# Two split subtractions of VectorE move later in its turn (four-layer graph network, one core)

## The chip, the core and the metric

The kernel runs on one core of a Trainium2 chip. TensorE (PE) multiplies matrices into PSUM; VectorE (DVE), ScalarE (ACT) and GpSimd (POOL) each run their own instruction stream; SyncE (SP) and POOL issue the DMAs. The engines meet through semaphores. Time is the device time of one execution in microseconds, and the figure to beat is the median of three executions, 5715.32 us (5713.85 to 5719.56).

## The reference, cut to what matters

Four graph layers over 3125 nodes with 16 features and 103125 edges, sorted by destination, each followed by a residual and a layer norm:

```
edge_index = jnp.stack([src, dst])
x = _layernorm(x + _L0_gnn_ref(x, edge_index, W1, b1, W2, b2))                       # two graph convolutions
x = _layernorm(x + _L1_gnn_ref(x, edge_attr_16, Ws, Wa, weight, w_comp, src, dst, edge_type_90))
x = _layernorm(x + _L2_gnn_ref(x, edge_index, edge_weight, weight, self_loop_weight))
x = _layernorm(x + _L3_gnn_ref(x, edge_attr_16, W_msg, b_msg, W_attn, b_attn, src, dst))
# what the lookup passes compute, for the first layer:
out = jax.ops.segment_sum(norm[:, None] * h[row], col, num_segments=num_nodes)
# the relational layer L1:
msg = jnp.einsum('ei,eio->eo', h_src, W_rel[rel_type]) * e
h_out = jax.ops.segment_sum(msg, dst, num_segments=n_nodes)
```

So three layers need, for each edge, the row of its source node (a lookup in a table of 3125 rows), and then a sum of these rows over the edges of each destination. L1 multiplies each row by one of 90 small matrices on the way.

## The kernel before, in words

The edges lie as 125 partitions by 825 columns and are worked through in 55 turns of 15 columns. A float32 value goes through TensorE exactly enough when it is cut into three bf16 parts: the high part, then the rounded rest, then the rest of that. ACT makes the bf16 copies, DVE makes the two subtractions between them. These cuts are the "split".

**A lookup pass** (`te_pass` for DVE and PE, `te_empty` for ACT, `te_gather` for POOL, `key_rows` for SP) runs three times: l0a, l0b, l2. In one turn T:

- ACT makes the one-hot matrices of turn T+2 from a row of keys that SP has loaded (`source_onehots`, L721 and L725), then copies the high part of turn T (`hi`), its rest after the first subtraction (`mid`) and after the second (`lo`).
- PE multiplies the one-hots of turn T with the table, in five sets of up to two columns (L1681); behind set j it sums group j of block T-3 (L1691), one-hot matrices of the destinations, which SP loads back from DRAM (`S_dram`, L464), times the split values.
- DVE multiplies each set by a mask (L1016) and reduces it (L1021) to nine looked-up columns. Between them stand the two subtractions for the turn before: `rest1` (L1035, needs `hi`) and `rest2` (L1039, needs `mid`).
- POOL gathers the other six columns by indirect DMA.

ACT copies `lo` only after `rest2`, and starts the next one-hots behind it. SP's queue is in order too: key row (which waits for the one-hots), six stores of split edge features in l0b, then `S_dram`, then the next feature load.

**The pass l0b** carries a second job along: it cuts the edge features, which the last layer needs, into three bf16 parts, a piece in each turn. ACT's copies are `feature_part` 0, 1 and 2, DVE's subtractions are `feature_rest` (L1044 for the first, which needs ACT's copy 0, and L1047 for the second, which needs copy 1), and SP stores the parts to `ef_parts` (L479). In l0a and l2 these functions emit nothing.

**The relational layer** (`l1_pass`, `l1_empty`, `l1_gather`, `l1_rows`) has the same 55 turns with three lookup sets (DVE: L1108, L1112) and eight sets of relation weights times values (L1123, L1128) that belong to the turn before. DVE ends a turn with `attend` (L1137); ACT copies the high part of its values, and DVE's `rest1` (L1145) and `rest2` (L1149) for that copy come in the next turn. A turn of this layer begins by loading a register from a schedule (`turn_at`, a TENSOR_LOAD at L384), the ring position of the values that the two subtractions read; then come `scalars` (L1132) and the sets. Two turns make one round of a hardware loop, which ends at L1186.

Each engine runs its instructions in the order in which the code issues them; no scheduler reorders them.

Of the kernel before, what the change touches and what calls it, by code (L numbers as in the profile page):

```python
# [152 lines left out]
def build(nc, x, src_pc, dst_pc, dst_next_pc, src_flat, dst_flat, dst_prev_flat, group_ends, ef_pc, efT, type_pc,  # L153
          weight_pc, W1, b1, W2, b2, Ws, WaT, VT, wcompT, l2w, slw, Wmsg, bmsg, Wattn, battn, out):
    ctx = ExitStack()
    with ctx:
# [532 lines left out]
        def _(act):  # L689
# [19 lines left out]
            def te_empty(p):  # L709
# [28 lines left out]
                def turn(it, par, half, stage=True):  # L738
                    if stage:
                        source_onehots(it + 2, par)  # L740
                    if not (isinstance(it, int) and it == 0):
                        feature_part(it - 1, 1 - par, 2, f_s2, it, f_rest, f_c2)
                    feature_part(it, par, 0, f_in[par], half * 16 + 16, f_x, f_c0, half)
                    act.wait_ge(t_dma[par], half * (16 * ND) + landed(n, par, 0))
                    if p == "l2":
                        act.wait_ge(t_weigh, it + 1)
                    else:
                        act.wait_ge(t_red, it * SETS + (n * TURNS + 2) * SETS)
                    copy(value_part(it, 0), tring[par]).then_inc(t_hi, 1)
                    if stage:  # L750
                        stage_turn(it + 2, par)
                    feature_part(it, par, 1, f_s1, it + 1, f_rest, f_c1)
                    act.wait_ge(t_r1, it + (n * TURNS + 3))
                    copy(value_part(it, 1), rest).then_inc(t_mid, 1)
                    act.wait_ge(t_r2, it + (n * TURNS + 1))
                    copy(value_part(it, 2), rest).then_inc(t_lo, 1)

# [156 lines left out]
        def _(dve):  # L914
# [84 lines left out]
            def te_pass(p):  # L999
# [47 lines left out]
                        v.tensor_tensor(f_rest[par], f_rest[par], f_parts[par][1], ALU.subtract).then_inc(f_s2, 1)  # L1047

                def turn(it, par, half_before, before=True, ahead=True):
                    if before:  # L1050
                        feature_rest(it - 1, 1 - par, True)
                    if before and p == "l2":
                        weigh(it - 1, 1 - par, half_before)
                    mult(it, par, 0)
                    mult(it, par, 1)
                    reduce(it, par, 0)
                    if before:
                        rest1(it - 1, 1 - par)
                    mult(it, par, 2)
                    reduce(it, par, 1)  # L1060
                    mult(it, par, 3)
                    reduce(it, par, 2)
                    if ahead:
                        find(it + 1, 1 - par)
                    if before:
                        rest2(it - 1)
                        feature_rest(it - 1, 1 - par, False)
                    mult(it, par, 4)
                    reduce(it, par, 3)
                    reduce(it, par, 4)  # L1070

                find(0, 0)
                turn(0, 0, None, before=False)
# [2 lines left out]
                    turn(it * 2 + 2, 0, it)  # L1076
                turn(TURNS - 2, 1, TURNS // 2 - 1)
                turn(TURNS - 1, 0, TURNS // 2 - 1, ahead=False)
                feature_rest(TURNS - 1, 0, True)
                if p == "l2":  # L1080
                    weigh(TURNS - 1, 0, TURNS // 2)
                rest1(TURNS - 1, 0)
                rest2(TURNS - 1)
                feature_rest(TURNS - 1, 0, False)
                dve.wait_ge(t_acc, n + 1)
# [2 lines left out]
            def l1_pass():  # L1088
# [62 lines left out]
                def turn(it, par, look=True, weigh=True, split=True, ahead=True, first=False):  # L1151
                    if split:
                        at = turn_at(DVE, it - 2)
                        rest1(it - 2, par, at)
                    if weigh:
                        scalars(it - 1, 1 - par)
                    order = []
# [6 lines left out]
                    for n, one in enumerate(order + [None]):  # L1164
# [2 lines left out]
                        if behind is not None:  # L1167
                            (reduce if behind[0] == "look" else w_reduce)(*((it, par) if behind[0] == "look" else (it - 1, 1 - par)), behind[1])
                        behind = one
                        if n == 3 and split:  # L1170
                            rest2(it - 2, at)
                        if n == 2 and look:
                            relations(it, par, not first)
                        if n == 6 and ahead:
                            find(it + 1, 1 - par)
                    if len(order) < 4 and split:
                        rest2(it - 2, at)
                    if len(order) < 7 and ahead:
                        find(it + 1, 1 - par)
# [724 lines left out]
```

## Time and profile before

| what | value |
|---|---|
| median of three executions | 5715.32 us |
| the profiled execution, and the span of its instructions | 5724.02 us, 5721.9 us |
| l0a, l0b, L1, l2 (steady stretches) | 487.7, 603.0, 844.3, 488.0 us |
| busy share of the span: PE, DVE, ACT, POOL | 77%, 75%, 51%, 56% |
| granted TensorE clock, mean of the span | 0.899 |

The profiled execution is 8.7 us above the median, and 2.1 us of it lie outside the span of its instructions. The rows further down give times in microseconds from the span's start. A row of the timeline has the start, the length, the engine, the source line, the operation, what it writes and reads, the shape and the number of instructions, and in brackets how long the engine sat idle before it and what ended that. "q" behind an engine's name is its sequencer, which loads registers, waits for semaphores and issues DMAs. All copies of ACT are made by one helper and so carry one line, L690; they are told apart by their shapes.

### The profile page before, as it was taken

How to read it: one execution, taken by the hardware profiler on the slowest of the kernel's cores; microseconds unless marked ns; L12 is line 12 of the kernel's file. 1: busy time of each engine (PE TensorE's matmuls, PEld its weight loads, DVE VectorE, ACT ScalarE, POOL GpSimd, SP SyncE). 2: the span in 40 equal slices, each digit the busy share in tenths (PEclk: the TensorE clock that was granted, in tenths of full speed). 3: DMA queues.
4: the chain of work that ended last, by engine and by line, in shares of the span. 5: the costliest groups of instructions: out<-in, count | busy, mean ns of one | idle time of the engine just before them, and what ended most of it. 6: DMA issues, size and time to landing. Idle time of an engine off the chain costs nothing. (4 is left out here: it accounts for less than half of the span.)

```text
span 5721.9 us, 126440 instructions
## 1 busy us (share of the span) xinstructions
PE 4415.7 (77%) x29811; PEld 3179.5 (56%) x29812; DVE 4318.5 (75%) x7320; ACT 2936.8 (51%) x6356; POOL 3207.5 (56%) x2486
## 2 busy tenths in 40 slices
PE   1258876777658888857886688888887999999994
PEld 0246654565536666636664666777666455555552
DVE  4856653555469999966664788888888899999998
ACT  1446643566423333316663067777776555555552
POOL 0157763666557776727774277777770444444442
PEclk8589996888769888869997899999999999999997
DMA  3433332444423333323342133443442222222220
GB/s 115 165 73 88 93 88 58 116 115 117 115 61 79 79 79 80 82 59 78 89 93 73 42 77 77 77 77 78 77 76 59 67 66 65 66 66 66 65 65 25
DMA packets 386172, 455.76 MB, mean 80 GB/s; under 512 B 150616, under 2 KB 318314, under 8 KB 386001
## 3 DMA queue, kind: packets, MB, share of 16 engines
q1 hardware_dynamic: 315926, 435.08, 27.2%
q0 software_dynamic: 68640, 19.90, 5.2%
q8 instruction: 25, 0.41, 0.0%
q10 hardware_dynamic: 1560, 0.18, 0.0%
q14 instruction: 21, 0.17, 0.0%
HBM read 400.43 MB, written 52.05 MB: 79 GB/s over the span
## 5 line engine op out<-in xcount | busy, mean ns | idle before, releaser
L644 POOL DMA_INDIRECT work<-table,work x990 | 1210.3, 1223 | 686.0 <-issue 370.3
L1681 PE MATMUL bank<-msplit,work 125*128 125x208 bf16 x8910 | 1029.1, 270 | 104.6 <-DVE wide L1016 39.8
L629 POOL DMA_INDIRECT ring<-table,stage x660 | 798.1, 1209 | 407.7 <-issue 267.8
L1681 PEld LDWEIGHTS bank<-msplit,work 125*128 125x128 bf16 x8910 | 814.9, 104 | 158.8 <-ACT work L725 40.3
L666 POOL DMA_INDIRECT wide<-x_table,wide x495 | 611.4, 1235 | 321.1 <-issue 136.4
L690 ACT ACTIVATE wide<-wide 125x240 f32 (+2 forms) x715 | 313.1, 447 | 814.3 <-DVE wide L1039 371.6
L1457 DVE TENSOR_TENSOR_SCAN work<-work,carry,bank 128x375 f32<-128x375 f32 x600 | 563.0, 981 | 197.4 <-issue 141.5
L686 POOL TENSOR_TENSOR work<-work 125x768 f32<-125x768 f32 x200 | 364.4, 1822 | 595.6 <-ACT work L902 595.6
L1691 PE MATMUL bank<-wide 125*128 x2700 | 409.2, 199 | 345.0 <-issue 253.4
L1016 DVE TENSOR_TENSOR wide<-bank,work 125x416 f32<-125x416 f32 (+1 forms) x825 | 444.5, 543 | 276.5 <-PE bank L1681 270.0
L1691 PEld LDWEIGHTS bank<-wide 125*128 125x128 bf16 x2700 | 261.5, 99 | 589.7 <-issue 522.0
L1851 PE MATMUL bank<-work 125*125 125x512 f32 x1200 | 549.4, 594 | 0.0
L721 ACT ACTIVATE work<-work,lows 125x1125 bf16<-125x1125 bf16 x330 | 388.3, 1225 | 135.8 <-DMA work<-key_dram 126.2
L1800 PE MATMUL bank<-work 125*125 125x256 f32 x1800 | 439.0, 378 | 0.0
L1021 DVE TENSOR_REDUCE work<-wide 125x32 f32<-125x416 f32 (+1 forms) x825 | 425.5, 532 | 0.0
L1623 PE MATMUL bank<-work,wide 90*128 90x256 bf16 x2475 | 380.3, 299 | 33.6 <-DVE wide L1123 32.4
L1783 PE MATMUL bank<-ident,work 125*128 125x125 f32 x1800 | 251.5, 276 | 198.5 <-DVE work L1457 197.2
L690 ACT ACTIVATE work<-bank 125x512 f32<-125x512 f32 x600 | 261.9, 489 | 258.4 <-PE bank L1792 258.4
L1510 DVE TENSOR_TENSOR work<-bank,wide 125x1536 f32<-125x1536 f32 x200 | 350.6, 1753 | 55.9 <-issue 51.7
L725 ACT ACTIVATE work<-work,one_col 125x1125 bf16<-125x1125 bf16 x330 | 388.7, 1226 | 5.4
L1783 PEld LDWEIGHTS bank<-ident,work 125*128 125x128 f32 x1800 | 190.4, 143 | 298.4 <-issue 296.7
L902 ACT ACTIVATE work<-work 125x768 f32<-125x768 f32 x200 | 168.8, 844 | 364.7 <-DVE work L1517 364.7
(259 smaller groups left out, 8544.9 us busy)
## 6 DMA issues: line engine op xcount, KB each, us to landing
wide<-S_dram SPq DMA_DIRECT2D x240, 480.0 KB, 3.5
work<-pen_dram SPq DMA_DIRECT2D x300, 187.5 KB
work<-key_dram SPq DMA_DIRECT2D x165, 281.2 KB, 3.9
work<-in_dst_flat SPq DMA_DIRECT2D x200, 183.1 KB
work<-ef_parts SPq DMA_DIRECT2D x500, 72.5 KB
S_dram<-work SPq DMA_DIRECT2D x60, 480.0 KB, 2.5
wide<-rel_dram SPq DMA_DIRECT2D x55, 468.8 KB
ef_parts<-wide SPq DMA_DIRECT2D x330, 58.6 KB
```

The costliest lines, as they stand in the source:

```text
L629: pool.indirect_dma_start(out=ring[:, k, 0:width], out_offset=None, in_=source, in_offset=bass.IndirectOffsetOnAxis(ap=stage[:, k:k + 1].b ...
L644: pool.indirect_dma_start(out=tring[par][:, NT + k, :], out_offset=None, in_=source, in_offset=bass.IndirectOffsetOnAxis(ap=tstage[par][:, ...
L666: pool.indirect_dma_start(out=tring1[par][:, NT1 + k, :], out_offset=None, in_=x_table, in_offset=bass.IndirectOffsetOnAxis(ap=tstage1[par ...
L690: copy = lambda o, i: nc.scalar.activation(o, i, ACT.Copy)
L1016: v.tensor_tensor(picked[j][:, 0:n_of], source, mask[par][:, 2 * j:2 * j + n_of, :].unsqueeze(2).to_broadcast([P, n_of, F, TH]), ALU.mult) ...
L1021: ins = v.tensor_reduce(tring[par][:, 2 * j:2 * j + n_of, :], picked[j][:, 0:n_of], X, ALU.add)
L1457: ins = v.tensor_tensor_scan(run_max[sl][:, half, :], rows[sl], bank[:, 2 + half, 0:GE], carry[:, half, ds(g, 1)], ALU.add, ALU.max)
L1681: ins = mm(bank[:, j % 4, c * 256:c * 256 + UW], oh[par][:, m, (2 * j + c) * P:(2 * j + c) * P + 128], parts[:, q, m, :, :].rearrange("p f ...
L1691: ins = mm(acc[:, ds(tile * AW, 3 * F)], Sb[slot][0:P, j * G + k, :], V[:, ds(group * G + k, 1), :, :].rearrange("p c q f -> p (c q f)"), ...
L1783: ins = nc.tensor.transpose(bank[:, 2 + half, k * P:(k + 1) * P], e2[sl][:, k, half * 128:(half + 1) * 128], idn)
L1800: ins = mm(bank[0:P, 6 + sl, 0:FF], SE[sl][:, k, :], run_maxT[sl][:, k, :], start=(k == 0), stop=(k == G - 1))
L1851: ins = mm(bank[0:P, 5 + sl, :], SB[sl][:, k, :], EP[sl][:, k, :, :].rearrange("p i w -> p (i w)"), start=(k == 0), stop=(k == G - 1))
```

## The change

Four groups of edits, all in the order of instructions; no instruction is added or taken away and no shape is changed.

1. In the lookup passes DVE's first feature subtraction moves from the start of the turn to a place between the second reduction and the fourth mask product.
2. The second feature subtraction moves from behind `rest2` to the end of the turn.
3. ACT's middle feature copy moves behind the `mid` copy of the values. Edits 1 to 3 have an effect in l0b alone.
4. In the relational layer `rest1` moves from the start of the turn to behind the first reduction, and `rest2` from behind the fourth entry of the turn's list to behind the sixth.

```diff
--- before.py
+++ after.py
@@ -749,9 +749,9 @@
                     copy(value_part(it, 0), tring[par]).then_inc(t_hi, 1)
                     if stage:
                         stage_turn(it + 2, par)
-                    feature_part(it, par, 1, f_s1, it + 1, f_rest, f_c1)
                     act.wait_ge(t_r1, it + (n * TURNS + 3))
                     copy(value_part(it, 1), rest).then_inc(t_mid, 1)
+                    feature_part(it, par, 1, f_s1, it + 1, f_rest, f_c1)
                     act.wait_ge(t_r2, it + (n * TURNS + 1))
                     copy(value_part(it, 2), rest).then_inc(t_lo, 1)
 
@@ -1047,8 +1047,6 @@
                         v.tensor_tensor(f_rest[par], f_rest[par], f_parts[par][1], ALU.subtract).then_inc(f_s2, 1)
 
                 def turn(it, par, half_before, before=True, ahead=True):
-                    if before:
-                        feature_rest(it - 1, 1 - par, True)
                     if before and p == "l2":
                         weigh(it - 1, 1 - par, half_before)
                     mult(it, par, 0)
@@ -1058,16 +1056,19 @@
                         rest1(it - 1, 1 - par)
                     mult(it, par, 2)
                     reduce(it, par, 1)
+                    if before:
+                        feature_rest(it - 1, 1 - par, True)
                     mult(it, par, 3)
                     reduce(it, par, 2)
                     if ahead:
                         find(it + 1, 1 - par)
                     if before:
                         rest2(it - 1)
-                        feature_rest(it - 1, 1 - par, False)
                     mult(it, par, 4)
                     reduce(it, par, 3)
                     reduce(it, par, 4)
+                    if before:
+                        feature_rest(it - 1, 1 - par, False)
 
                 find(0, 0)
                 turn(0, 0, None, before=False)
@@ -1076,10 +1077,10 @@
                     turn(it * 2 + 2, 0, it)
                 turn(TURNS - 2, 1, TURNS // 2 - 1)
                 turn(TURNS - 1, 0, TURNS // 2 - 1, ahead=False)
-                feature_rest(TURNS - 1, 0, True)
                 if p == "l2":
                     weigh(TURNS - 1, 0, TURNS // 2)
                 rest1(TURNS - 1, 0)
+                feature_rest(TURNS - 1, 0, True)
                 rest2(TURNS - 1)
                 feature_rest(TURNS - 1, 0, False)
                 dve.wait_ge(t_acc, n + 1)
@@ -1151,7 +1152,6 @@
                 def turn(it, par, look=True, weigh=True, split=True, ahead=True, first=False):
                     if split:
                         at = turn_at(DVE, it - 2)
-                        rest1(it - 2, par, at)
                     if weigh:
                         scalars(it - 1, 1 - par)
                     order = []
@@ -1167,13 +1167,17 @@
                         if behind is not None:
                             (reduce if behind[0] == "look" else w_reduce)(*((it, par) if behind[0] == "look" else (it - 1, 1 - par)), behind[1])
                         behind = one
-                        if n == 3 and split:
+                        if n == 1 and split:
+                            rest1(it - 2, par, at)
+                        if n == 5 and split:
                             rest2(it - 2, at)
                         if n == 2 and look:
                             relations(it, par, not first)
                         if n == 6 and ahead:
                             find(it + 1, 1 - par)
-                    if len(order) < 4 and split:
+                    if len(order) < 1 and split:
+                        rest1(it - 2, par, at)
+                    if len(order) < 5 and split:
                         rest2(it - 2, at)
                     if len(order) < 7 and ahead:
                         find(it + 1, 1 - par)
```

VectorE in one turn of l0b, before. L1016 is the mask product (with `t_mask` the first of the turn), L1035 and L1039 are `rest1` and `rest2`, L1044 and L1047 the two feature subtractions; `f_c0` and `f_c1` come from ACT's feature copies, `t_hi` and `t_mid` from its value copies:

```order
L1044 TENSOR_TENSOR wide<-wide 125x240 [waits f_c0]
...
L1016 TENSOR_TENSOR wide<-bank,work 125x416 [waits t_mask]
...
L1035 ISA [waits t_lo,t_hi]
L1035 TENSOR_TENSOR wide<-work,wide 125x240
...
L1039 ISA [waits t_mid]
L1039 TENSOR_TENSOR wide<-wide 125x240
L1047 TENSOR_TENSOR wide<-wide 125x240 [waits f_c1]
...
L1016 TENSOR_TENSOR wide<-bank,work 125x208 [waits t_red,t_te]
```

VectorE in the same turn of l0b, now (these lines keep their numbers):

```order
L1016 TENSOR_TENSOR wide<-bank,work 125x416 [waits t_mask]
...
L1035 ISA [waits t_lo,t_hi]
L1035 TENSOR_TENSOR wide<-work,wide 125x240
...
L1044 TENSOR_TENSOR wide<-wide 125x240 [waits f_c0]
...
L1039 ISA [waits t_mid]
L1039 TENSOR_TENSOR wide<-wide 125x240
...
L1016 TENSOR_TENSOR wide<-bank,work 125x208 [waits t_red,t_te]
...
L1047 TENSOR_TENSOR wide<-wide 125x240 [waits f_c1]
```

The wait for `f_c0` no longer stands ahead of the turn's mask products but behind three of them, and the second subtraction no longer stands between `rest2` and the last mask product.

ScalarE in one turn of l0b, the piece of the difference: 125x15x16 with `t_r1` is the `mid` copy, 125x240 with `f_s1` the middle feature copy, 125x15x16 with `t_r2` the `lo` copy:

```order
 L690 ACTIVATE wide<-work 125x15x16 [waits t_red,t_dma0]
 L690 ACTIVATE work<-src_i 125x6
+L690 ACTIVATE wide<-wide 125x15x16 [waits t_r1]
 L690 ACTIVATE wide<-wide 125x240 [waits f_s1]
-L690 ACTIVATE wide<-wide 125x15x16 [waits t_r1]
 L690 ACTIVATE wide<-wide 125x15x16 [waits t_r2]
```

The copy that needs `rest1` now comes ahead of the copy that needs the first feature subtraction, as DVE makes them.

VectorE at the start of a turn of the relational layer, before. L1137 is `attend` of the turn before, L1145 `rest1`, L1132 `scalars`, L1108 and L1112 the first lookup product and its reduction, L1123 the first weight product:

```order
L1137 TENSOR_TENSOR wide<-wide 125x15x16 [waits u_msum]
L384 ISA
L384 TENSOR_LOAD wide
L1145 ISA [waits u_lo,u_hi]
L1145 TENSOR_TENSOR wide<-wide 125x480
...
L1132 ISA [waits u_x]
L1132 TENSOR_TENSOR wide<-wide,per_edge 125x15
L1103 ISA
L1108 TENSOR_TENSOR wide<-bank,wide 125x442 [waits u_mask,u_red,u_te]
```

The same place now (these lines stand one number later, as a line was added above them):

```order
L1138 TENSOR_TENSOR wide<-wide 125x15x16 [waits u_msum]
L384 ISA
L384 TENSOR_LOAD wide
L1132 REGISTER_ALU
L1133 ISA [waits u_x]
L1133 TENSOR_TENSOR wide<-wide,per_edge 125x15
L1104 ISA
L1109 TENSOR_TENSOR wide<-bank,wide 125x442 [waits u_mask,u_red,u_te]
...
L1113 TENSOR_REDUCE wide<-wide 125x34 [waits u_pick]
L1146 ISA [waits u_lo,u_hi]
L1146 TENSOR_TENSOR wide<-wide 125x480
```

The wait for `u_hi` now stands behind `scalars`, two products and a reduction; the register load stays at the start of the turn.

## Rows read from the trace of the kernel before

**Rows 1.** Stages l0a, l0b, relational: busy per engine, granted clock, DMA share, GB/s.

```profile
343.80:831.50 487.70, 409.21 (x3645) 318.66 (x3645) 303.82 (x699) 309.89 (x423) 386.54 (x318) 0.98 0.38 89
945.90:1548.90 603.00, 451.59 (x3651) 361.89 (x3651) 335.61 (x811) 361.50 (x588) 393.88 (x318) 0.83 0.47 115
1665.70:2510.00 844.30, 684.25 (x5124) 509.09 (x5122) 788.42 (x1504) 295.64 (x471) 579.84 (x470) 0.89 0.32 77
```

**Rows 2.** Waits of DVE in l0b: us in total, times, longest.

```profile
DVE wide L1044 <- ACT wide L690: 229.4, 52, 4.7
```

**Rows 3.** Line L1044: length in ns (min/median/max), first and last start.

```profile
L1044 DVE TENSOR_TENSOR wide<-wide x55: 397/408/410, 945.9 to 1547.4; 125x240 f32<-125x240 f32 x55
```

**Rows 4.** Timeline of l0b, all engines, 998 to 1024 us.

```profile
998.34 2.35 ACT L725 ACTIVATE work<-work,one_col 125x1125 bf16<-125x1125 bf16 x2
...
1003.13 0.40 DVE L1035 TENSOR_TENSOR wide<-work,wide 125x240 f32<-125x240 f32 x1
...
1005.09 0.38 SPq L464 DMA_DIRECT2D wide<-S_dram  x1
...
1005.62 0.40 DVE L1039 TENSOR_TENSOR wide<-wide 125x240 f32<-125x240 f32 x1
...
1006.46 2.34 ACT L721 ACTIVATE work<-work,lows 125x1125 bf16<-125x1125 bf16 x2
...
1010.67 0.49 PE L1691 MATMUL bank<-wide 125*128 x3 [0.38 <-DMA wide<-S_dram]
...
1011.68 0.39 ACT L690 ACTIVATE wide<-work 125x240 f32 x1
...
1015.52 1.25 PE L1681 MATMUL bank<-msplit,work 125*128 125x208 bf16 x12
...
1016.81 0.59 DVE L1016 TENSOR_TENSOR wide<-bank,work 125x416 f32<-125x416 f32 x1 [0.98 <-PE bank L1681]
...
1018.00 0.40 DVE L1039 TENSOR_TENSOR wide<-wide 125x240 f32<-125x240 f32 x1
...
1021.43 2.35 ACT L725 ACTIVATE work<-work,one_col 125x1125 bf16<-125x1125 bf16 x2
```

**Rows 5.** Timeline of l0b, all engines, 1112 to 1130 us.

```profile
1112.69 2.35 ACT L725 ACTIVATE work<-work,one_col 125x1125 bf16<-125x1125 bf16 x2
...
1124.00 0.47 PE L1691 MATMUL bank<-wide 125*128 x3 [0.91 <-DMA wide<-S_dram]
...
1127.82 1.24 PE L1681 MATMUL bank<-msplit,work 125*128 125x208 bf16 x12
```

**Rows 6.** Line L721 in l0b: ACT's idle time ahead of it, us, times.

```profile
  PE bank L1681: 7.2, 11
```

**Rows 7.** Waits of DVE in the relational layer, 1680 to 2500 us.

```profile
DVE wide L1145 <- ACT wide L690: 50.9, 53, 1.0
```

**Rows 8.** Timeline of the relational layer, 2008.5 to 2027 us.

```profile
2008.80 0.41 DVE L1137 TENSOR_TENSOR wide<-wide 125x240 f32<-125x240 f32 x1
...
2010.85 0.61 DVE L1108 TENSOR_TENSOR wide<-bank,wide 125x442 f32<-125x442 f32 x1
...
2022.32 1.21 POOL L666 DMA_INDIRECT wide<-x_table,wide  x1 [2.15 <-ACT wide L690]
...
2024.17 1.47 PE L1623 MATMUL bank<-work,wide 90*128 90x256 bf16 x12
2024.43 0.41 DVE L1137 TENSOR_TENSOR wide<-wide 125x240 f32<-125x240 f32 x1
...
2025.82 0.66 DVE L1145 TENSOR_TENSOR wide<-wide 125x480 f32<-125x480 f32 x1 [0.98 <-ACT wide L690]
...
2026.48 0.61 DVE L1108 TENSOR_TENSOR wide<-bank,wide 125x442 f32<-125x442 f32 x1
```

**Rows 9.** Line L384 on DVE's sequencer, windows 2008 to 2010.5 and 2024 to 2026.

```profile
L384 DVEq TENSOR_LOAD <-wide x1: 315/315/315, 2009.3 to 2009.3; - x1
...
L384 DVEq TENSOR_LOAD <-wide x1: 306/306/306, 2024.5 to 2024.5; - x1
```

## The prediction, written before the result was known

> **What bounds the kernel now.** I read the windows of the stages first, then DVE's waits in the two stages that the change touches, then the timelines there. The windows [rows 1] show that l0b takes 603.0 us for the same 55 turns that take 487.7 us in l0a, and that the relational layer takes 844.3 us, 788.4 of them with DVE busy. A turn of l0b takes 11.14 us: line L1044 runs once in a turn, 55 times from 945.9 to 1547.4 us, so 601.5/54 [rows 3].
>
> In l0b DVE waits 229.4 us in 52 turns, 4.4 us in each, for ACT's feature copy [rows 2]. That is a large row, and the change moves exactly this wait. But it is idle time, and what it is worth is decided by whatever else arrives as late. Two loops run through the turn.
>
> The first is ACT's: one-hots, feature copies, `hi`, then DVE up to `rest2`, then `lo`, then the next one-hots. It closes in one turn.
>
> The second runs through SP and closes in two turns. Finished one-hots let SP issue the key row, the six feature stores and then `S_dram`; when that has landed PE starts the first sum group and its sets 1 to 3; set 3 lets DVE make its mask product, the reduction and `rest2`; ACT's `lo` and one-hots follow. One pair of turns shows it whole [rows 4]: one-hots end at 998.34 + 2.35 = 1000.69; `S_dram` is issued at 1005.09 (4.40 later); the sum group starts at 1010.67, released by that DMA (5.58); set 3 ends at 15.52 + 1.25 = 1016.77 (6.10); DVE's product starts at 1016.81 after 0.98 us of waiting for it (0.04); `rest2` at 1018.00 (1.19); the one-hots end at 1023.78 (5.78). Sum 23.09 us for two turns, 11.55 for one. So in this pair the DMA and PE set the time, and DVE stood waiting for PE although its turn had begun with a wait for ACT.
>
> In the relational layer DVE is the bound, and its only steady wait is `rest1` for ACT's `hi`: 50.9 us in 53 turns, 0.96 each [rows 7].
>
> **Edits 1 to 3, l0b.** No instruction or DMA is added. What the ACT loop would be without the wait at the start: one-hots start at 1006.46, `hi` ends at 1011.68 + 0.39 = 1012.07, 5.61 later; from `rest1` to `rest2` it is 1005.62 - 1003.13 = 2.49 where PE is not late; the moved subtraction adds at most its own 0.41 [rows 3]; from `rest2` to the next one-hots 1006.46 - 1005.62 = 0.84; 0.05 for a semaphore. Sum 9.40 us a turn [rows 4]. Of the 11.14 this loop no longer needs 1.74.
>
> The SP loop is untouched by the edits: its DVE part begins at the fourth mask product, and both subtractions have left the stretch from there to `rest2` or were never in it. So it becomes the bound. With PE at full clock all through it is shorter than in the pair above: one-hots end at 1112.69 + 2.35 = 1115.04, the sum group starts at 1124.00 (8.96), set 3 ends at 1129.06 (5.06) [rows 5]; with 0.04 + 1.19 + 5.78 as above, 21.03 for two turns, 10.5 for one. PE's granted clock in l0b is 0.83 [rows 1], between its two levels, which is full speed in two thirds of the time (2 x 0.83 - 1 = 0.66) and half in one third. Between 10.5 and 11.55 that gives 0.66 x 10.5 + 0.34 x 11.55 = 10.86 us. ACT's one-hots also wait for PE's last set, 7.2 us in 11 turns [rows 6], 0.13 a turn, and nothing takes that wait away: I take 10.96. Gain 0.18 x 54 = 10 us. Bounds: 10.5 in each turn (gain 35) and 11.55 in each turn (loss 22).
>
> The other moves cost nothing for these reasons. ACT's middle feature copy comes behind `mid`; what it needs is now made before the fourth product, over 1 us ahead of `rest2`, for which `lo` waits anyway. The second subtraction ends the turn; its taker, ACT's last feature copy, stands behind the one-hots, some 5 us later. SP's next feature load waits for the first subtraction; that one now ends before `rest2`, and the next key row needs the one-hots that come 5.78 us after `rest2`, so the load has gone by then, and nothing behind it in SP's queue is held. POOL is released by `rest1`, which comes no later.
>
> **Edit 4, relational layer.** At first sight the 0.96 us goes in each turn, 53 x 0.96 = 51 us. But the wait for `hi` covers something: each turn begins with a register load that keeps its place. In a turn in mid-round `attend` starts at 2024.43 and the load runs from 2024.5 to 2024.8; in a turn after the loop's end `attend` starts at 2008.80 and the load runs from 2009.3 to 2009.6, half a microsecond later because the branch stands ahead of it [rows 8, 9]. `scalars` and the first lookup product come behind the load on DVE's sequencer. I take 0.25 us to prepare each, a little under the load's own 0.31: the product starts at 2025.3 instead of 2026.48, and at 2010.1 instead of 2010.85. `rest1` is still to be done, later: of the 0.66 us from its start to the product [rows 8] I count 0.57 for it and the rest for the small `scalars`. What is saved is 1.18 - 0.57 = 0.61 in one kind of turn and 0.75 - 0.57 = 0.18 in the other, 0.40 on the mean, x 53 = 21 us. Bounds: 0, if preparing takes as long as the wait did, and 51, if the load hides as well.
>
> What covers this: `hi` was there by 2025.82, and `rest1` in its new place starts after 2026.5. PE has the first two weight sets ready at 2024.17 + 1.47 = 2025.64, and the second of them is wanted after `rest1` [rows 8]. `rest2`, two products and two reductions later, still ends before ACT's one-hots, behind which its copy stands. POOL sits idle 2.15 us ahead of a turn's first gather [rows 8], more than a turn gets shorter. No DMA is moved.
>
> VectorE's queue is 8 instructions deep by the Trainium skill (Advanced Engine Details and Errata, Engine Queue Depths). By that the sequencer could have loaded the register and queued the next work while the reductions before `attend` were still running. Here the load starts 0.1 us after `attend` has started and not sooner [rows 8, 9], so the trace does not show it run ahead of an instruction that waits for a semaphore; the rival for it is the second below.
>
> **The sum.** 10 + 21 = 31 us off the profiled execution's 5724.0, of which the span is 5721.9: 5693. The median shown is 5715.3, 8.7 below that execution, so 5684.
>
> **Rivals.**
>
> 1. DVE's wait in l0b was the bound after all: then the turn falls to the 9.40 of the ACT loop, (11.14 - 9.40) x 54 = 94, with 21 a gain of 115, 5600 us. For it: the size of the wait. Against it: the pair of turns that the SP loop fills to the last 0.1 us.
> 2. The register load hides in the relational layer: 51 + 10 = 61, 5654. For it: no other DVE wait is left there. Against it: the load's start behind `attend`.
> 3. No change that shows: preparing the turn eats the whole 0.96 and the SP loop gives nothing, 5708 to 5716. For it: both stages have a second bound close behind the first.
> 4. Slower, by PE's clock. DVE asks for nothing earlier from the DMA, so PE rests longer ahead of each sum group, and each stretch of work begins at the lower level, 1.2 GHz. In l0b every turn then is like the pair at 11.55: 22 us lost. In the relational layer PE is busy 684 us at a granted 0.89; at 0.72 that is 684 x 0.89/0.72 = 846, above the 844 that the stage takes now, so the gain there is gone and 2 us more. Together 24 us, 5739. It decides from a clock of about 0.74 in the relational layer (684 x 0.89/0.74 = 823 = 844 - 21). For it: l0a has 0.98 and l0b 0.83 with the same matrix work. Against it: in the relational layer the turns get shorter, and PE's rests with them.
>
> The Trainium skill (TensorE: Matmul & The Clock Gate, HAM oscillation) describes this loss: a kernel that waits for a DMA between bursts of matmuls falls to the half clock in each wait and starts every burst slow. The granted clock of l0b agrees with it; whether the change makes it worse no row here shows.
>
> **How the numbers follow.** Forecast 0.50; rival 1 0.07; rival 2 0.15; rival 3 0.19; rival 4 0.09. The forecast's own range is from both bounds halved: 5664 to 5703. The range for 8 in 10 reaches to rival 2 below and rival 3 above: 5648 to 5714. About 0.2% (11 us) is what a measurement of this kernel can tell from no change. Faster by more than that: rivals 1 and 2 and most of the forecast, 0.70; within: rival 3 and a little of the forecast, 0.21; slower: 0.09.
>
> **What would show it.** L1044 should lose nearly all of its wait, and L1016's waits for PE in l0b should grow by most of it: the turn stays near 10.9 us. If it falls under 10 us, rival 1 holds. After each `rest2` the chain back should lead through PE's third set to `S_dram`. In the relational layer `rest1` should show no wait, and instead a short idle time should stand ahead of `scalars`: about 0.2 us in mid-round, 0.6 us after the loop's end; a turn should take 15.2 us instead of 15.6. No idle time there means rival 2. If the stage's clock is under 0.8 and DVE waits for PE in it, rival 4 holds. The prediction is wrong in its ground if l0b's turn moves by more than 0.6 us either way.

## The result, and the profile after

The changed kernel takes 5703.81 us (median of 12 runs) beside 5720.28 us for the kernel before, measured side by side: a ratio of 0.9974, 95% interval 0.9966 to 0.9981. It is faster, by 0.26% or about 15 us, where 31 us were forecast. The forecast set out from three runs with a median of 5715.32 us, 5 us under the 5720.28 measured here; 31 us off the latter would be 5689. The profiled execution took 5709.95 us with a span of 5707.8 us, 14.1 us under the span of before.

The three stages of [rows 1], in the windows of the changed kernel (window, its length, busy us of PE, PEld, DVE, ACT and POOL, granted clock, DMA share, GB/s):

```profile
343.60:831.90 488.30, 412.66 (x3645) 325.51 (x3645) 304.33 (x699) 309.63 (x423) 387.31 (x318) 0.95 0.39 89
948.00:1554.50 606.50, 446.48 (x3648) 354.08 (x3648) 339.71 (x808) 360.38 (x585) 390.94 (x318) 0.82 0.47 114
1669.00:2496.00 827.00, 700.41 (x5131) 523.39 (x5128) 795.18 (x1505) 297.35 (x472) 588.80 (x471) 0.85 0.32 79
```

l0b is no shorter, it has become 3 us longer. The whole gain lies in the relational layer. Two source rows give the turns (duration in ns, first and last start): line L1044 in l0b, which answers to [rows 3], and `attend` in the relational layer.

```profile
L1044 DVE TENSOR_TENSOR wide<-wide x55: 397/400/440, 948.2 to 1553.6; 125x240 f32<-125x240 f32 x55
L1138 DVE TENSOR_TENSOR wide<-wide x55: 409/410/411, 1668.8 to 2493.5; 125x240 f32<-125x240 f32 x55
```

An l0b turn takes (1553.6 - 948.2)/54 = 11.21 us; it was 11.14. From the first `attend` to the last it is 824.7 us in the relational layer; in the trace of before this stretch is 842.7 us:

```profile
L1137 DVE TENSOR_TENSOR wide<-wide x55: 409/410/411, 1664.5 to 2507.2; 125x240 f32<-125x240 f32 x55
```

So 18.0 us are won there, and the first `attend` comes 4.3 us later than it did (1668.8 against 1664.5). That is the 14.1 us, to within half a microsecond.

**l0b: the wait moved.** The waits of DVE and of PE from 948 to 1554 us (total, times, longest):

```profile
DVE wide L1016 <- PE bank L1685: 225.3, 150, 6.4
DVE wide L1035 <- ACT wide L690: 40.8, 26, 2.0
```

```profile
PE bank L1695 <- DMA wide<-S_dram: 78.9, 30, 4.4
PE bank L1695 <- issue: 55.9, 79, 1.9
```

The same waits in the kernel before, 946 to 1548 us ("issue" is idle time for which the profile names no releaser):

```profile
DVE wide L1016 <- PE bank L1681: 36.0, 50, 2.2
...
PE bank L1691 <- issue: 98.8, 110, 3.0
PE bank L1691 <- DMA wide<-S_dram: 24.8, 24, 2.0
```

L1044's wait of [rows 2] has gone to nothing. In its place DVE waits 225 us for PE at its mask products; over l0b of before that was 36 us. PE in turn waits 78.9 us for `S_dram`, before 24.8. The timeline shows how it goes, two turns from 1159 to 1184 us:

```profile
1159.79 1.22 ACT L725 ACTIVATE work<-work,one_col 125x1125 bf16<-125x1125 bf16 x1
...
1164.99 0.38 SPq L464 DMA_DIRECT2D wide<-S_dram  x1
...
1168.11 2.36 ACT L725 ACTIVATE work<-work,one_col 125x1125 bf16<-125x1125 bf16 x2
...
1170.61 0.49 PE L1695 MATMUL bank<-wide 125*128 x3 [3.72 <-DMA wide<-S_dram]
...
1170.99 2.26 PE L1685 MATMUL bank<-msplit,work 125*128 125x208 bf16 x12
...
1173.29 0.59 DVE L1016 TENSOR_TENSOR wide<-bank,work 125x416 f32<-125x416 f32 x1 [5.68 <-PE bank L1685]
...
1175.36 1.25 PE L1685 MATMUL bank<-msplit,work 125*128 125x208 bf16 x12
...
1176.64 0.59 DVE L1016 TENSOR_TENSOR wide<-bank,work 125x416 f32<-125x416 f32 x1 [0.42 <-PE bank L1685]
...
1177.83 0.40 DVE L1039 TENSOR_TENSOR wide<-wide 125x240 f32<-125x240 f32 x1
...
1181.27 2.36 ACT L725 ACTIVATE work<-work,one_col 125x1125 bf16<-125x1125 bf16 x2
```

The one-hots end at 1161.01, 1170.47 and 1183.63. The first turn is the ACT loop, 9.46 us, beside the 9.40 of the forecast; the second takes 13.16. Together they are the SP loop of the forecast, step by step beside [rows 4]: `S_dram` issued 3.98 after the one-hots (was 4.40), the sum group 5.62 later (5.58), set 3 finished 6.00 later (6.10), the product 0.03 later (0.04), `rest2` 1.19 later (1.19), the next one-hots 5.80 later (5.78). Sum 22.62 us for two turns. What the short turn wins, DVE then spends in one piece of 5.68 us waiting for PE's set 1.

**The relational layer: the wait went, the load came out.** DVE's waits there (1670 to 2496 us), and its timeline over one turn after the loop's end and the start of one in mid-round:

```profile
DVE wide L1133 <- issue: 23.6, 52, 0.7
DVE wide L1146 <- ACT wide L690: 0.9, 1, 0.9
```

```profile
2006.35 0.41 DVE L1138 TENSOR_TENSOR wide<-wide 125x240 f32<-125x240 f32 x1
2007.42 0.18 DVE L1133 TENSOR_TENSOR wide<-wide,per_edge 125x15 f32<-125x15 f32 x1 [0.67 <-issue]
2007.71 0.62 DVE L1109 TENSOR_TENSOR wide<-bank,wide 125x442 f32<-125x442 f32 x1
2008.25 0.68 DVE L1124 TENSOR_TENSOR wide<-bank,wide 125x512 f32<-125x512 f32 x1
...
2009.36 0.65 DVE L1146 TENSOR_TENSOR wide<-wide 125x480 f32<-125x480 f32 x1
2009.93 0.69 DVE L1124 TENSOR_TENSOR wide<-bank,wide 125x512 f32<-125x512 f32 x1
...
2021.92 0.41 DVE L1138 TENSOR_TENSOR wide<-wide 125x240 f32<-125x240 f32 x1
2022.57 0.18 DVE L1133 TENSOR_TENSOR wide<-wide,per_edge 125x15 f32<-125x15 f32 x1 [0.25 <-issue]
2022.80 0.62 DVE L1109 TENSOR_TENSOR wide<-bank,wide 125x442 f32<-125x442 f32 x1
2023.42 0.69 DVE L1124 TENSOR_TENSOR wide<-bank,wide 125x512 f32<-125x512 f32 x1
```

The 51 us of [rows 7] are gone, and 23.6 us of idle time that nothing is named for stand ahead of `scalars`: 0.25 us in mid-round, 0.67 after the loop's end. The first lookup product follows `attend` by 0.88 us in the one (2022.80 - 2021.92) and 1.36 in the other (2007.71 - 2006.35), where [rows 8] has 2.05 in both.

### The profile page after: what moved, and what is told of

The parts are those of the page before. It is cut to its first block and busy times, and to the rows that moved or that the text cites. A ratio compares the mean times of both kernels' runs of the same rounds, so it can differ in the third digit from the quotient of the medians.

```text
span 5707.8 us, 126388 instructions
## 1 busy us (share of the span) xinstructions
PE 4426.3 (78%) x29811; PEld 3193.4 (56%) x29812; DVE 4331.4 (76%) x7320; ACT 2937.0 (51%) x6356; POOL 3214.0 (56%) x2486
## 3 DMA queue, kind: packets, MB, share of 16 engines
q10 hardware_dynamic: 1560, 0.18, 0.0%
## 5 line engine op out<-in xcount | busy, mean ns | idle before, releaser
L1016 DVE TENSOR_TENSOR wide<-bank,work 125x416 f32<-125x416 f32 (+1 forms) x825 | 448.4, 543 | 475.0 <-PE bank L1685 470.1
L721 ACT ACTIVATE work<-work,lows 125x1125 bf16<-125x1125 bf16 x330 | 388.2, 1224 | 127.7 <-DMA work<-key_dram 124.1
L1627 PE MATMUL bank<-work,wide 90*128 90x256 bf16 x2475 | 395.4, 309 | 57.0 <-DVE wide L1124 56.8
```

The source lines that it names most:

```text
L1016: v.tensor_tensor(picked[j][:, 0:n_of], source, mask[par][:, 2 * j:2 * j + n_of, :].unsqueeze(2).to_broadcast([P, n_of, F, TH]), ALU.mult) ...
```

## Experiments

All times are medians beside runs of the kernel before on the same chip; the ratio is to these. Those of the kernel before have medians between 5716.72 and 5720.28 us, so a difference between two kernels that were not measured side by side is good to some 4 us.

### Each half of the change alone

Edits 1 to 3 alone: the change without its part in the relational layer's `turn`. Edit 4 alone: only that part.

> Edits 1 to 3 alone, relational layer as before. Theory: in l0b the loop over two turns through SP's queue, the S_dram landing and PE's sets is the bound, so DVE's wait for the feature copy goes and the same time comes back as a wait for PE: l0b's turn 11.1 to 11.3 us, whole kernel within 6 us of before (5714 to 5726). Rival (the moved subtraction is worth the forecast 10 us and more): 5700 to 5710, with l0b's turn under 11.0.

> Edit 4 alone, l0b as before. Theory: all of the gain is here, 53 turns x 0.27 us = 14 us: 5702 to 5709, turns of the relational layer alternating 15.1 and 15.6 us. Rival (edits 1 to 3 carry part of the gain): 5709 to 5716.

Edits 1 to 3: 5720.55 us against 5717.82, ratio 1.0004 (0.9995 to 1.0013). Edit 4: 5698.27, ratio 0.9964 (0.9951 to 0.9978). The source rows, of l0b in the first kernel and of `attend` in the second:

```profile
L1044 DVE TENSOR_TENSOR wide<-wide x55: 397/400/435, 947.5 to 1552.5; 125x240 f32<-125x240 f32 x55
```

```profile
L1137 DVE TENSOR_TENSOR wide<-wide x55: 409/410/411, 1660.7 to 2484.0; 125x240 f32<-125x240 f32 x55
```

Edits 1 to 3 leave l0b's turn at (1552.5 - 947.5)/54 = 11.20 us and the time where it was. Edit 4 alone takes 842.7 - 823.3 = 19.4 us out of the relational layer's trace and 20 us off the time, more than the 14 us expected: it came out faster than the stated window, and the turn's 0.27 us (from the alternation of 15.1 and 15.6) left out the two turns behind the loop, which give 1.5 us, and the nine of 15.8 to 15.9 us in the trace of before, 2.0 us. All of the gain belongs to edit 4.

### S_dram's issue ahead of the feature stores

In l0b's loop on SP, once in the changed kernel and once in the kernel before:

```diff
                             key(it * 2 + (j + 5))
+                            dst_onehots(it * 2 + (j + 1), 1 - j)
                             features_out(it * 2 + (j + 1), 1 - j)
                         else:
                             key(it * 2 + (j + 5))
-                        dst_onehots(it * 2 + (j + 1), 1 - j)
+                            dst_onehots(it * 2 + (j + 1), 1 - j)
```

> The changed kernel with SP's S_dram load issued ahead of the six feature stores instead of behind them, in l0b's loop. Theory (SP loop over two turns, 22.6 us, is the bound): the issue moves from 4.0 to about 1.0 us after the one-hots, the landing with it, the loop falls to about 19.6 us for two turns, 9.8 a turn, beside ACT's 9.46: l0b 65 to 90 us shorter, 5615 to 5645. Rival 1 (PE's clock alone makes each second turn long, whatever the landing): less than 15 us, 5690 to 5705. Rival 2 (S_dram lands when the DMA engines have carried the stores, not so long after its issue): the landing stays near 9 us after the one-hots and the time near 5700.

> The kernel before with the same new order on SP. Theory: the SP loop is gone here too, but now DVE's wait for the feature copy at the turn's start binds (ACT loop 10.4 to 10.6 us a turn): l0b 30 to 45 us shorter than before, 5675 to 5690. So the difference from the changed kernel with this order is more than the 15 us that the two kernels differ by without it: 40 to 60 us. Rival (the wait in front of the turn never costs anything): the difference stays at 15 us.

On the changed kernel: 5662.68 us, ratio 0.9905 (0.989 to 0.992). On the kernel before: 5694.48, ratio 0.996 (0.9947 to 0.9974). The subtraction's source rows in l0b, and PE's waits from 945 to 1506 us in the first of the two:

```profile
L1045 DVE TENSOR_TENSOR wide<-wide x55: 396/419/442, 946.0 to 1505.3; 125x240 f32<-125x240 f32 x55
```

```profile
L1045 DVE TENSOR_TENSOR wide<-wide x55: 400/409/472, 942.7 to 1519.7; 125x240 f32<-125x240 f32 x55
```

```profile
PE bank L1696 <- issue: 109.1, 106, 2.5
PE bank L1686 <- DVE wide L1017: 11.0, 3, 7.7
```

In the first of the two `S_dram` is issued 0.96 us after the one-hots on the mean, in the changed kernel 3.95. PE no longer waits for it at all, and the turn falls from 11.21 to (1505.3 - 946.0)/54 = 10.36 us, 46 us in the trace and 41 in the time. Neither rival named there can do that: the transfer follows its issue, and the landing was what the turn waited for. But the loop was expected to fall to 9.8 a turn, and the time to 5645 us or less. What is longest on PE now is idle time ahead of its sum groups without a releaser: 109 us, beside 55.9 in the changed kernel and 98.8 in the kernel before. That it is the new bound is not shown.

In the kernel before the same order gives (1519.7 - 942.7)/54 = 10.69 us a turn. So with the S_dram wait gone, edits 1 to 3 are worth 0.33 us a turn, 18 us in the traces; the two kernels differ by 32 us in the time instead of 15, of which edit 4's 20 leave 12. The expected sign and mechanism, at a smaller size than the 40 to 60 us expected, and the time lies above its window too: the moved wait does cost something, as soon as the SP loop is not there to fill the same time.

### The register load and the branch in the relational layer

The load later, behind the first lookup product and reduction:

```diff
                     if split:
-                        at = turn_at(DVE, it - 2)
                     if weigh:
                         scalars(it - 1, 1 - par)
 ...
                         if n == 1 and split:
+                            at = turn_at(DVE, it - 2)
                             rest1(it - 2, par, at)
```

And, in another kernel, four turns in a round:

```diff
-                with dve.Fori(0, (TURNS - 3) // 2) as it:
-                    for j in range(2):
-                        turn(it * 2 + (j + 2), j)
+                with dve.Fori(0, (TURNS - 3) // 4) as it:
+                    for j in range(4):
+                        turn(it * 4 + (j + 2), j % 2)
```

> The changed kernel, but DVE's register load of the relational layer's turn stands right ahead of the first value subtraction, behind the first lookup product and reduction, instead of at the turn's start. Theory (the register load stands between attend and scalars in every turn because the wait that covered it is gone): idle time ahead of scalars falls by the load's 0.31 us in both kinds of turn, 14.8 and 15.3 us alternating, 10 to 16 us less than the changed kernel, 5687 to 5695 beside 5703. Rival (PE's first weight set of a turn arrives late anyway and sets the turn): DVE waits 0.3 us longer for PE instead, under 4 us gained.

> The changed kernel, DVE's loop of the relational layer with four turns in a round instead of two. Theory (the loop's branch, not the turn's parity, makes the turn after the loop's end 0.5 us longer): three of four turns take 15.1 us, one 15.6; 13 x 0.5 = 6 us less, 5694 to 5700 beside 5703. Rival (another engine's loop or the buffer's parity makes each second turn long): 15.1 and 15.6 alternate as before, no change.

The late load: 5682.56 us, ratio 0.9933 (0.9919 to 0.9946), 21 us under the changed kernel, beyond the window. Four turns in a round: 5699.91, ratio 0.9968 (0.9956 to 0.998); 4 us less, inside the window, though its interval overlaps that of the changed kernel. The rows of `attend` of the two, in this order:

```profile
L1138 DVE TENSOR_TENSOR wide<-wide x55: 409/410/413, 1665.5 to 2467.1; 125x240 f32<-125x240 f32 x55
```

```profile
L1138 DVE TENSOR_TENSOR wide<-wide x55: 409/410/412, 1661.4 to 2479.0; 125x240 f32<-125x240 f32 x55
```

801.6 and 817.6 us, against 824.7: 23 us and 7 us. In the second kernel's trace three turns of four take 15.0 to 15.1 us and one 15.6, with one more of 15.6 in the 52, so the branch makes the long turn, not the parity. The timeline of the late load at a turn's start, in mid-round:

```profile
2009.07 0.41 DVE L1138 TENSOR_TENSOR wide<-wide 125x240 f32<-125x240 f32 x1
2009.39 0.17 DVE L1133 TENSOR_TENSOR wide<-wide,per_edge 125x15 f32<-125x15 f32 x1
2009.51 0.62 DVE L1109 TENSOR_TENSOR wide<-bank,wide 125x442 f32<-125x442 f32 x1
2010.05 0.68 DVE L1124 TENSOR_TENSOR wide<-bank,wide 125x512 f32<-125x512 f32 x1
```

From `attend` to the first weight product it is 0.98 us (2010.05 - 2009.07); in the changed kernel 1.50 (2023.42 - 2021.92). Of the 0.52 us between them the start of `scalars` has 0.33 (0.65 to 0.32), the product behind `scalars` 0.11 (0.23 to 0.12), and the weight product 0.08 (0.62 to 0.54). So the exposed load costs more than its own 0.31: the two instructions behind it also start later behind one another. In its new place the load (on DVE's sequencer, duration in ns, start) runs while the weight product does:

```profile
L384 DVEq TENSOR_LOAD <-wide x1: 304/304/304, 2010.3 to 2010.3; - x1
```

### PE's rests and its clock

Twelve more matmuls behind set 0 of each l0b turn, into PSUM columns that nobody reads. And, in another kernel, the five sum groups one lookup set later:

```diff
                     for j in range(SETS):
                         look_up(it, par, j)
+                        if p == "l0b" and summed and j == 0:
+                            for k in range(12):
+                                mm(acc[:, 1700:1700 + UW], oh[par][:, k % HALVES, 0:128], ...)
```

```diff
+                    behind = 1 if p == "l0b" else 0
                     for j in range(SETS):
                         look_up(it, par, j)
-                        if summed:
-                            sum_group(*summed, j)
+                        if summed and j >= behind:
+                            sum_group(*summed, j - behind)
+                    if summed and behind:
+                        sum_group(*summed, SETS - 1)
```

> The changed kernel with 12 more matmuls of a lookup set's shape on PE in each l0b turn, behind set 0, into columns of the sum's PSUM that nobody reads: 1.24 us of work at full clock in the place where PE rests 0.5 us in one turn and 3.5 us in the next. Theory (sets 1 and 2 of the turn that waits for S_dram run at half clock because PE rested ahead of them, and that is what takes back the short turn's gain): sets 1 and 2 run faster in the long turns, l0b's two turns fall by 0 to 1.5 us although work was added, 5665 to 5703. Rival (the half clock has nothing to do with the rest): each short turn gets 1.2 us longer and no set faster, 27 x 1.2 = 30 us slower, 5725 to 5740.

> The changed kernel, l0b's five sum groups on PE each one lookup set later (the first behind set 1, not behind set 0), so that the wait for S_dram stands behind set 1. Theory (SP loop over two turns: S_dram landing, then sets 1 to 3 and DVE's fourth product): one set of 1.24 to 2.26 us leaves the loop, two turns fall from 22.6 to about 20.5 to 21.3, 0.65 to 1.05 a turn, 35 to 57 us less: 5645 to 5670. Rival (PE's clock over the whole stage is the bound, not where its wait stands): within 10 us of the changed kernel.

With the added matmuls: 5713.93 us, ratio 0.9993 (0.9984 to 1.0002), so 10 us slower than the changed kernel, between what the theory and the rival said. With the sums later: 5720.18, ratio 1.0006 (0.9997 to 1.0015), 16 us slower; the theory missed clearly, and the rival named no slowdown either.

The first one answers half of its question. This is one wait of the kernel with the added matmuls (L1709), on PE:

```profile
1192.40 1.24 PE L1709 MATMUL bank<-msplit,work 125*128 125x208 bf16 x12
1195.37 0.47 PE L1695 MATMUL bank<-wide 125*128 x3 [1.73 <-DMA wide<-S_dram]
1195.75 1.25 PE L1685 MATMUL bank<-msplit,work 125*128 125x208 bf16 x12
...
1197.81 2.26 PE L1685 MATMUL bank<-msplit,work 125*128 125x208 bf16 x12
...
1200.62 2.26 PE L1685 MATMUL bank<-msplit,work 125*128 125x208 bf16 x12
```

The rest ahead of the sum group is 1.73 us instead of 3.72, and set 1 takes 1.25 us instead of 2.26. But sets 2 and 3 of the same turn then take 2.26 each: here the half clock came later and did not go away. Most turns fared better. Counted over 52 turns of l0b, set 1 took over 1.7 us in 27 turns of the changed kernel and in 4 here, set 2 in 20 and in 3; and PE rested over 1 us ahead of the first sum group in 26 turns there and in 6 here. From that sum group to the end of set 3 these 6 took 6.52 us on the mean, the other 45 that could be read 5.10. So the half clock of these sets goes with PE's rest. But set 0 was slow in 26 turns here and in 7 there, and the turn did not get shorter: 11.48 us, beside 11.21. The added work itself stands in the loop, so what full clock alone would be worth is not shown.

The kernel with the later sums shows what else binds. PE's waits from 947 to 1560 us:

```profile
PE bank L1695 <- issue: 135.4, 157, 2.3
PE bank L1685 <- DVE wide L1016: 10.1, 2, 7.3
```

The wait for `S_dram`, 78.9 us, is gone, and idle time without a releaser grew from 55.9 to 135.4 us, by 79.5; the kernel before has 98.8 of it. Each sum group begins with two register loads on PE's sequencer. Behind a set of twelve matmuls 0 to 0.45 us of idle time stand there; in this kernel two sum groups of each turn stand behind the six matmuls of set 4 or behind another sum group, with 0.5 to 1.5 us of it each in the turns I read. The loads as its cause are argued from their place, not tested in this kernel, and the last kernel below, which moves two of them, does not bear it out.

### The edits that helped, together

> The changed kernel with three of the edits tried so far together: SP's S_dram load ahead of the feature stores in l0b, DVE's register load behind the first lookup product and four turns in a round in the relational layer. Theory (the stages follow each other, so the gains add): 41 + 21 + 4 = 66 us less than the changed kernel, 5630 to 5645. Rival (what one edit frees the other takes, or the load and the branch of the relational layer cover each other): 5645 to 5662.

> The kernel with the three edits together, and in the three lookup passes PE loads the registers of the turn's last sum group together with those of the fourth, behind the twelve matmuls of set 3, instead of behind the six of set 4. Theory (with the S_dram wait gone, l0b is bound by PE's own sequence: the last sum group waits about 0.9 us for its two register loads, and the half clock follows): l0b's turn 0.3 to 0.6 us shorter than with the three edits alone, l0a and l2 a little or nothing, 16 to 35 us less. Rival (PE's idle time ahead of the last sum group is covered by DVE and ACT): within 5 us of the three edits.

The three together: 5638.74 us, ratio 0.986 (0.9845 to 0.9875), 65 us under the changed kernel: the gains add. With PE's registers of the last two sum groups loaded together: 5633.32, ratio 0.985 (0.9836 to 0.9863). That is 5 us less, where 16 to 35 were expected, and the intervals overlap: by the time, the rival. In its trace the l0b turn is 10.28 us beside 10.42, but PE's idle time without a releaser ahead of the sum groups did not fall: 114.7 us in 74 pieces, beside 114.1 in 102 (945 to 1506 us). The bound that is left in l0b is not settled by it; these kernels are 1.4 to 1.5% faster than the kernel before.

## Why the prediction was right or wrong, point by point

**The bound of l0b: right in kind.** L1044's wait went, the waits at L1016 took its place, and the chain behind a late `rest2` leads through set 3 to `S_dram`. The turn moved by 0.07 us, within the 0.6 that was set as the mark. The 9.40 us of the ACT loop show up as 9.46 in each short turn. Rival 1 (5600 us) failed: with the wait gone l0b took no less.

**The price of the SP loop: the step that failed.** The forecast took 10.5 us a turn at full clock, 11.55 at half, weighted them by the stage's granted clock to 10.86, added 0.10, and got 10 us of gain. Measured: 11.21, no gain in the time (edits 1 to 3 alone, 1.0004) and some 3 to 4 us lost in the traces. Two things were priced too low.

The 10.5 was put together from the quick pieces of two different pairs of turns ([rows 4, 5]), as if they could be had at once. The pair of [rows 5], which gave the quick sets, took 21.72 us as a whole and not 21.03, from 1115.04 to the end of this row of ACT:

```profile
1134.40 2.36 ACT L725 ACTIVATE work<-work,one_col 125x1125 bf16<-125x1125 bf16 x2
```

And the stage's mean clock was the wrong weight. Over 49 such loops in each trace, all but those at the start of the stage, from the end of one-hots through the next `S_dram` to the end of the one-hots that follow its `rest2`, the means are (us; the last column is PE's rest ahead of the sum group, which is part of the second):

```
                         one-hots  issue to   sum group   set 3 to  rest2 to   sum    PE's
                         to issue  sum group  to set 3    rest2     one-hots          rest
before                     3.96      5.83       5.32        1.65      5.82     22.58  0.54
after, short turn first    4.04      5.49       6.29        1.25      5.80     22.87  3.00
after, long turn first     3.87      6.02       5.01        2.25      5.58     22.73  0.26
after, S_dram first        0.96      7.76       5.01        1.47      5.76     20.96  0.12
```

Each of these loops ends on the one-hots of two turns later, so its sum is two turns whatever binds; only the links tell which loop it is. In the second row PE rests until `S_dram` has landed, and `rest2` comes 1.25 us behind set 3, the 0.03 + 1.19 of the timeline above: none of its links has slack. In the third PE hardly rests, and `rest2` comes 1.00 us later behind set 3. So in each pair of turns the loop of the second row binds, and that is the one with the slow sets: in all 26 turns in which PE had rested 1.3 to 4.4 us ahead of the first sum group set 1 took 2.26 us, in the 25 others, with rests of at most 0.6 us, 1.24 or 1.25. There are no more slow sets than before (set 1 took over 1.7 us in 31 turns of the kernel before, in 27 now) and the stage's clock hardly moved, from 0.83 to 0.82; but now they stand where the pair is decided.

Beside the forecast's quick loop of 21.03 us the binding loop takes 22.87: 1.23 more from the sum group to set 3 (6.29 against 5.06), 0.57 more from the one-hots to the sum group (9.53 against 8.96), and 0.04 elsewhere. Half of 22.87 is above the 11.21 because the stage's first four turns, 8.2 to 10.0 us, run before the loop has closed. The lever was the place of `S_dram` in SP's queue: 46 us in the trace. The last row shows that with it PE's rest went, and sets 1 to 3 take 5.01 us; how much of the 46 us is the earlier landing and how much the clock stays open.

The forecast's range, 5664 to 5703, comes out of "both bounds halved" only when the halves of the two stages are combined as the root of the sum of their squares; added up they give 5657 to 5711.

**The relational layer: right in mechanism, close in size partly by luck.** Forecast 21, measured 18.0 in the trace of the changed kernel and 20 us by edit 4 alone. The first product was to start 0.87 us after `attend` in mid-round and 1.30 after the loop's end; it starts at 0.88 and 1.36. `rest1` was counted at 0.57 and takes 2009.93 - 2009.36 = 0.57. Idle time ahead of `scalars` was to be 0.2 and 0.6; it is 0.25 and 0.67. But a turn gained less: in mid-round 0.51 us (15.65 to 15.14) and not 0.61, most of the rest being the 0.08 us by which the weight product comes later behind the lookup product (0.62 instead of 0.54); after the loop's end 0.05 (15.62 to 15.57) and not 0.18. That is 0.28 on the mean instead of 0.40, 14.6 us over 52 turns. The other 3.5 us come from turns that the forecast did not count: 2.0 from the nine long ones of before and 1.5 from the two behind the loop.

**Rivals 2 and 3.** The load does not hide: with nothing but its place changed the kernel gains 21 us more. For the depth of VectorE's queue in the Trainium skill (Advanced Engine Details and Errata, Engine Queue Depths) this means: a queue of 8 lets the load be covered where instructions that are ready stand ahead of it, as behind the first product and reduction, and not where, as at the turn's start, `attend` waits there for what DVE itself has yet to finish. Rival 3, no change that shows, had one half right: the SP loop gave nothing. Its other half, that preparing the turn eats the whole wait, holds for the turns after the loop's end alone.

**Rival 4.** In the relational layer it failed: the granted clock fell from 0.89 [rows 1] to 0.85, not to 0.74, and DVE waits 0.5 us for PE in the whole of it. In l0b its mechanism is what the rows show: DVE's wait became PE's rest, 78.9 us for `S_dram` instead of 24.8. In the two turns shown above, 1159 to 1184 us, the granted clock is 0.53 in the rest of 3.72 us, 0.50 in the set 1 of 2.26 us behind it and 1.00 in set 3. The Trainium skill (TensorE: Matmul & The Clock Gate, HAM oscillation) tells of the same: a wait for a DMA, then a slow burst. The rows agree, in 26 turns of 26. Its price was too high, 11.55 us a turn and 22 us lost; measured are 11.21 and 3 to 4 us.

## What to carry to other kernels

A wait that leaves a row of its own is worth no more than the slack of the next loop through the same turn: lay the loops out over as many turns as they need to close, and price each from one and the same stretch, because quick pieces from different turns seldom come together, and at the clock that stands in the loop that binds, not at the stage's mean. When a wait goes, look for what had started under it: a register load and a branch at the turn's start cost nothing while a wait of 51 us covered them, and came out as 24 us of idle time once it was gone; put such a load behind work that is already queued. In a queue that issues in order, such as SP's, issue first what the bound waits for: here that one move was worth more than the whole change.

## What the runs showed of the hardware

A register load on DVE's sequencer that takes 0.31 us cost 0.52 us of the turn where it stood at the start with nothing queued behind `attend`; one product later, in the turn shown, DVE has no idle time around it. A loop's branch on DVE cost the turn behind it about half a microsecond (15.6 beside 15.1 us). In l0b of the changed kernel set 1 took 2.26 us behind each of the 26 rests of PE of 1.3 to 4.4 us and 1.24 or 1.25 behind the 25 of at most 0.6 us. And 12 matmuls added in a wait brought set 1 back to 1.25 from 2.26 us in most turns, while set 0 became slow in 26 turns instead of 7: PE's extra 1.24 us a turn, 64 us over 52 turns, cost 10 us of time.
